# Gate logits from the node products: 16 more columns of centred gate weights in a graph layer with experts

**Profiler page.** One profiled execution on the slowest core, in us unless ns is written; L12 is line 12 of the kernel. 1 busy time (PEld: TensorE's weight loads), 2 busy tenths in 40 slices (PEclk: granted clock), 3 DMA queues, 4 the chain that ended last, 5 costly groups with the idle time before them and its releaser, 6 DMA issues.

```text
span 870.2 us, 16143 instructions
## 1 busy us (share of the span) xinstructions
PE 747.9 (86%) x3804; PEld 408.2 (47%) x3850; DVE 666.3 (77%) x1901; ACT 463.8 (53%) x1338; POOL 486.5 (56%) x482
## 2 busy tenths in 40 slices
PE   0686569999999999999999999999877379999994
PEld 0662234444444444444444444444755356667762
DVE  8999749999999999999999999999662722222220
ACT  0469746666666666666666666666336002222221
POOL 9100177777777777777777777771000024566653
PEclk9998969999999999999999999999997659999998
DMA  9239333344344344344344333353365037655551
GB/s 206 77 96 258 109 82 106 112 130 139 105 127 128 103 127 128 108 133 134 107 134 129 109 108 103 103 107 58 132 208 171 16 121 211 143 105 107 102 102 14
DMA packets 52871, 104.39 MB, mean 120 GB/s; under 512 B 11719, under 2 KB 24219, under 8 KB 52583
## 3 DMA queue, kind: packets, MB, share of 16 engines
q0 software_dynamic: 28560, 65.87, 29.4%
q1 hardware_dynamic: 23721, 37.89, 14.8%
q10 hardware_dynamic: 552, 0.17, 0.1%
HBM read 83.11 MB, written 19.58 MB: 118 GB/s over the span
## 4 chain that ended last, share of the span: by engine, by line
DVE 39%; PE 29%; issue 14%; DVEq 5%; ACT 4%; DMA 3%; another core or an unknown queue 3%; POOL 1%; ACTq 0%; POOLq 0%; SPq 0%
DVE big L1078 7%; PE ps L1555 6%; PE ps L1574 6%; DVE big L1082 5%; DVE big L1076 5%; DVE big L1105 5%; DVE big L1073 5%; PE ps L1412 3%; PE ps L1398 3%; DMA out_dram<-big,sidx 2%; ACT big L763 2%; DVEq L1096 1%; PE ps L1542 1%; DVE big L1060 1%
## 5 line engine op out<-in xcount | busy, mean ns | idle before, releaser
L618 POOL DMA_INDIRECT big<-node_tab,big x185 | 197.3, 1067 | 56.4 <-issue 43.6
L1412 PE MATMUL ps<-big,onehot 128*64 128x256 f32 x1480 | 200.3, 391 | 21.2 <-ACT onehot L812 13.1
L1398 PE MATMUL ps<-wf,big 128*128 128x512 f32 x370 | 201.7, 627 | 2.0 <-DVE big L1051 1.4
L801 ACT ACTIVATE big<-big 128x128 f32<-128x128 f32 x555 | 181.0, 390 | 12.4 <-DVE big L1073 12.3
L1412 PEld LDWEIGHTS ps<-big,onehot 128*64 128x64 f32 x1480 | 93.8, 136 | 157.7 <-issue 112.3
L608 POOL DMA_INDIRECT big<-edge_tab,idx x144 | 136.1, 945 | 43.9 <-issue 24.4
L1105 DVE TENSOR_TENSOR big<-big,ps 128x512 f32 x185 | 125.4, 678 | 1.3 <-DVE big L1105 0.4
L649 POOL DMA_INDIRECT big<-y_tab,eidx x35 | 34.4, 982 | 123.2 <-DVE eidx L1266 112.8
L1078 DVE TENSOR_TENSOR big<-ps,big 128x384 f32<-128x384 f32 x185 | 101.4, 548 | 0.0
L781 ACT COPY big<-ps 128x128 f32<-128x128 f32 x47 | 12.5, 265 | 154.6 <-PE ps L1382 154.6
L608 POOL DMA_INDIRECT big<-edge_tab,idx_all x41 | 39.4, 960 | 91.7 <-DVE idx_all L1040 79.5
(11 more groups left out here) (250 smaller groups left out, 1123.5 us busy)
## 6 DMA issues: line engine op xcount, KB each, us to landing
big<-in_L_ffn_w_dram SPq DMA_DIRECT2D x32, 512.0 KB, 5.0
big<-zero SPq DMA_DIRECT2D x1, 5120.0 KB, 31.2
big<-node_tab,big POOLq DMA_INDIRECT x185, 3.8
edge_tab<-big SPq DMA_DIRECT2D x1, 2380.0 KB
big<-edge_tab,idx POOLq DMA_INDIRECT x144, 2.3
x<-in_x_dram SPq DMA_DIRECT2D x1, 2240.0 KB
node_tab<-big SPq DMA_DIRECT2D x10, 224.0 KB
out_dram<-x SPq DMA_DIRECT2D x10, 224.0 KB
```

Of the source, the lines that this page charges most:

```text
L618: nc.gpsimd.indirect_dma_start(xg[:, slot, :, :].rearrange("p a c -> p (a c)"), None, node_tab, bass.IndirectOffsetOnAxis(ap=rec_u[:, m4, ...
L801: ins = nc.scalar.activation(msg[:, t, 5 + i, :], msg[:, t, 8, :], ACT.Copy, scale=rec[:, m4, t, R_U + i:R_U + i + 1])
L1398: mm(ps[:, t % 2, :], h[:, b, 128 * t:128 * t + 128], wf2[:].rearrange("p g c -> p (g c)"), start=True, stop=False)
L1412: ins = mm(ps[COLS * half:COLS * half + COLS, 2 + t, 256 * part:256 * part + 256], lanes, msg[:, t, 4 * half + 2 * part:4 * half + 2 * par ...
```

**Timings so far.**

| what | value |
|---|---|
| time, median of 3 runs | 875.46 us (875.0 to 876.12) |
| the profiled execution: its own time / its span | 872.0 us / 870.2 us |
| period of one chunk in the node stage (L1158 to L1158) | 4.09 us |
| node stage, 610 to 655 us: busy PE / DVE / ACT | 37.33 / 28.94 / 16.87 us, PE clock 0.98 |
| 655 to 660 us, PE clock | 0.50 |
| 660 to 678 us: busy PE, clock | 18.00 us of 18.00, 0.91 |
| 678 to 686, 686 to 693, 693 to 703 us, PE clock | 0.65, 0.50, 0.50 |
| stores of y_tab, first and last issue | 658.69 and 674.84 us |
| stores of the output rows in the node stage (L505), issue to landing | 4.85 us |
| row indices written (L1266) | 702.63 us |
| ACT copy of 128x128 from PSUM (L781), mean | 0.265 us |

**Reference program.**

```python
def _layernorm(x, axis=-1, eps=1e-05):
    m = jnp.mean(x, axis=axis, keepdims=True)
    v = jnp.var(x, axis=axis, keepdims=True)
    return (x - m) / jnp.sqrt(v + eps)
...
        xs = x[:, :C] @ (W_in2f_s / np.sqrt(C))
        xv = jnp.einsum('nci,cf->nfi', x[:, C:].reshape(n, C, 3), W_in2f_v) / np.sqrt(C)
...
        S = shifted_softplus(S)
        S = S @ (W2_s / np.sqrt(C))
        V = jnp.einsum('nci,cd->ndi', V, W2_v) / np.sqrt(C)
        return jnp.concatenate([S, V.reshape(n, 3 * C)], axis=1)
...
            raw_gates = jax.nn.softmax(jnp.einsum('bnd,de->bne', x, w_gating), axis=-1)
...
    x = x + _L0_gnn_ref(_layernorm(x, axis=-1), ...)
    x = x + _L0_ffn_ref(_layernorm(x, axis=-1)[None], L0_ffn_w_gating, L0_ffn_w1, L0_ffn_w2)[0]
```

**Patch.** Before, the logits were computed from the normalized rows. Now the node products carry them. The input weights and W2 get 16 more columns each: the gate weights with their mean over all 512 rows taken off, and W2 multiplied by these. The product of the first normalized x gives 16 logit columns per part; POOL adds the parts and multiplies by the standard deviation of x. In the node stage the 16 columns of the three vector parts are summed by a reduction and added to those of the scalar part. At the end the two are added, and scaled by the reciprocal deviation after the row maximum is taken off. The rows are normalized and stored to y_tab after the exponential is issued. The transposes of the node stage use three PSUM banks instead of four, and the scalar outputs get bank 3.

```diff
@@ project, first stage (PE, ACT, SP, POOL)
-                    ins = mm(ps[0:P, 4 + b, C * m:C * m + C], xT[:, b, P * m:P * m + P],
-                             (win_s_sb if m == 0 else win_v_sb)[:], start=True, stop=True)
+                    ins = mm(ps[0:P, 4 + b, CW * m:CW * m + CW] if m < 3 else last_part(b), xT[:, b, P * m:P * m + P],
+                             winx[:, m, :], start=True, stop=True)
...
-                nc.scalar.copy(tab_sb[:, b, :], ps[0:P, 4 + b, :]).then_inc(s_tabsb, 1)
+                wait_if(act, s_xwp, c - 1)
+                nc.scalar.copy(tab_sb[:, b, 0:3, :].rearrange("p m d -> p (m d)"), ps[0:P, 4 + b, 0:3 * CW])
+                nc.scalar.copy(tab_sb[:, b, 3, :], last_part(b)).then_inc(s_tabsb, 1)
...
-                sp.dma_start(node_tab[bass.ds(P * c, SPLIT), :], tab_sb[0:SPLIT, b, :]).then_inc(s_tabst[b], 16)
+                sp.dma_start(node_tab[bass.ds(P * c, SPLIT), :].rearrange("p (m d) -> p m d", m=4),
+                             tab_sb[0:SPLIT, b, :, 0:C]).then_inc(s_tabst[b], 16)
...
+            for c in range(NC):
+                pool.wait_ge(s_tabsb, c + 1)
+                g_.tensor_copy(xw_parts[:, c, :, :], tab_sb[:, c % 2, :, C:CW]).then_inc(s_xwp, 1)
...
+            g_.tensor_tensor(xw[:], xw_parts[:, :, 0, :], ln_t[:, 5, :].unsqueeze(2).broadcast_to([P, NC, NE]),
+                             ALU.mult).then_inc(s_xw, 1)
@@ weights, before the edge loop (PE; ACT copies gate_w, w2T and the last result)
+            for k in range(2):
+                nc.tensor.transpose(ps[:, 5, C * (k + 1):C * (k + 2)], w2x[:, k, 0:C], ident[:])
...
+            mm(gate, ident[:], winx[:, :, C:CW], start=True, stop=False)
+            for m in range(4):
+                ins = mm(gate, step_diff[:], winx[:, m:m + 1, C:CW].broadcast_to([C, 4, NE]), start=False, stop=m == 3)
...
+            mm(ps[:, 5, 3 * C:3 * C + NE], w2T[:, 0, :], gate_w[:, 0, :], start=True, stop=True)
+            mm(ps[:, 5, 3 * C + NE:3 * C + 4 * NE], w2T[:, 1, :], gate_w[:, 1:4, :].rearrange("c m e -> c (m e)"),
+               start=True, stop=True).then_inc(s_wwmm, 1)
@@ node stage (PE, DVE)
             def sums_T(c, b):
-                wait_if(pe, s_aTv, c - 1)
-                wait_if(pe, s_aTa, c - 1)
                 for k in range(2):
+                    if k == 0:
+                        wait_if(pe, s_aTa, c - 1)
+                    else:
+                        wait_if(pe, s_aTv, c)
...
-                mm(ps[0:P, 4 + c % 3, 0:C], spT[:, b, :], w2[:, 0, :], start=True, stop=True)
+                wait_if(pe, s_x1, c)
+                mm(ps[0:P, 3, 0:CW], spT[:, b, :], w2x[:, 0, :], start=True, stop=True)
                 for i in range(3):
-                    ins = mm(ps[0:P, 4 + c % 3, C * (i + 1):C * (i + 2)], vT[:, b, i, :], w2[:, 1, :], start=True, stop=True)
+                    ins = mm(ps[0:P, 4 + c % 3, CW * i:CW * (i + 1)], vT[:, b, i, :], w2x[:, 1 + i, :], start=True, stop=True)
...
-                v.tensor_tensor(xc[:, 0:C], xc[:, 0:C], ps[0:P, 4 + c % 3, 0:C], ALU.add)
+                of_v = ps[0:P, 4 + c % 3, 0:3 * CW].rearrange("p (i d) -> p i d", i=3)
+                v.tensor_reduce(lg_v[:], of_v[:, :, C:CW].rearrange("p i e -> p e i"), AX.X, ALU.add).then_inc(s_lgv, 1)
+                v.tensor_tensor(xc[:, 0:C], xc[:, 0:C], ps[0:P, 3, 0:C], ALU.add)
+                dve.wait_ge(s_lgv, c + 1)
+                v.tensor_tensor(lg[:, c, :], lg_v[:], ps[0:P, 3, C:CW], ALU.add)
@@ gating (DVE, ACT; the PE transposes and logit products yn_T, logits, logits_T are gone)
             norm_scales(1)
-            dve.wait_ge(s_sqrt, 3)
-            norm_finish(1)
...
-            twos(dve, NC, logits)
...
-            dve.wait_ge(s_lgT, 1)
-            link(v.tensor_reduce(gs[:, 0, :], lg, AX.X, ALU.max))
-            v.tensor_tensor(g[:, 0, :, :], lg, by_expert(gs[:, 0, :]), ALU.subtract).then_inc(s_gmax, 1)
+            link(v.tensor_tensor(lg[:], lg[:], xw[:], ALU.add))
+            link(v.tensor_reduce(gs[:, 0, :], lg[:], AX.X, ALU.max))
+            link(v.tensor_tensor(g[:, 3, :, :], lg[:], by_expert(gs[:, 0, :]), ALU.subtract))
+            dve.wait_ge(s_sqrt, 3)
+            norm_finish(1)
+            dve.wait_ge(s_norm, 2)
+            v.tensor_tensor(g[:, 0, :, :], g[:, 3, :, :], by_expert(rstd[:]), ALU.mult).then_inc(s_gmax, 1)
...
-            act.wait_ge(s_norm, 2)
+            act.wait_ge(s_gmax, 1)
+            nc.scalar.activation(g[:, 1, :, :], g[:, 0, :, :], ACT.Exp).then_inc(s_gexp, 1)
             def norm_y(c, b, n):
-                wait_if(act, s_ynT, c - 1)
                 wait_if(act, s_yst[b], 32 * n)
...
-            norm_y(0, 0, 0)
-            norm_y(1, 1, 0)
-            ahead(act, NC, norm)
+            twos(act, NC, norm_y)
```

More of the change, by code:

```diff
@@ L56 @@
 NE = 16
+CW = C + NE
 WITHIN = "the smaller of a count of thresholds and the last bucket"
@@ L145, in build @@
         tri = sb("tri", [P, P])
-        ones = sb("ones", [P, P])
+        ones = sb("ones", [128, 128])
         ones3 = sb("ones3", [128, 128], BF16)
-        win_s_sb = sb("win_s_sb", [C, C])
-        win_v_sb = sb("win_v_sb", [C, C])
+        winx = sb("winx", [C, 4, CW])
         wf1 = sb("wf1", [128, HALF, C])
@@ L164, in build @@
         w2_raw = front(C, [2, C])
-        w2 = sb("w2", [C, 2, C])
-        wg = sb("wg", [C, 4, NE])
+        w2x = sb("w2x", [C, 4, CW])
+        gate_w = front(C, [4, NE])
+        w2T = front(C, [2, C])
         x = sb("x", [P, NC, D])
@@ L174, in build @@
         xT = sb("xT", [128, 2, 4 * P])
-        tab_sb = front(P, [2, D])
+        tab_sb = front(P, [2, 4, CW])
+        xw_parts = front(P, [NC, 4, NE])
+        xw = sb("xw", [P, NC, NE])
+        lg = sb("lg", [P, NC, NE])
+        lg_v = sb("lg_v", [P, NE])
         assert NB * 4 * C == 5 * ESLOT
@@ L238, in build @@
         tile_iota = sb("tile_iota", [P, ETILES])
-        lgT = sb("lgT", [NE, NC, P])
         late = carve(part_of_big(EBASE + 11 * ESLOT, 3 * ESLOT))
@@ L353, in build @@
         s_yn = sem("s_yn")
-        s_ynT = sem("s_ynT")
-        s_yT = sem("s_yT")
+        s_xwp = sem("s_xwp")
+        s_xw = sem("s_xw")
+        s_neg = sem("s_neg")
+        s_gatemm = sem("s_gatemm")
+        s_gatew = sem("s_gatew")
+        s_wwmm = sem("s_wwmm")
+        s_ww = sem("s_ww")
+        s_lgv = sem("s_lgv")
         s_yst = [sem(f"s_yst{b}") for b in range(2)]
-        s_lgmm = sem("s_lgmm")
-        s_lg = sem("s_lg")
         s_gmax = sem("s_gmax")
@@ L362, in build @@
         s_lateconst = sem("s_lateconst")
-        s_lgT = sem("s_lgT")
         s_sread = sem("s_sread")
@@ L423, in ahead, with last_part @@
                 step(c, c % 2, c // 2, lambda k, c=c: c + k < count)
+        def last_part(b):
+            return ps[0:P, 0, 320:320 + CW] if b else ps[0:P, 1, 0:CW]
         def each(count, step):
@@ L449, in _ @@
             sp.dma_start(w2_raw[:, 1, :], w2v_in).then_inc(s_win, 16)
-            sp.dma_start(wg[:], wg_in.rearrange("(a f) e -> f a e", f=C)).then_inc(s_win, 16)
             in_two(sp, ea, ea_in.rearrange("(p k) f -> p k f", k=EC), s_eain)
@@ L455, in store_tab @@
                 wait_apart(sp, s_tabsb, c + 1, s_sp_tick)
-                sp.dma_start(node_tab[bass.ds(P * c, SPLIT), :], tab_sb[0:SPLIT, b, :]).then_inc(s_tabst[b], 16)
-                sp.dma_start(node_tab[bass.ds(P * c + SPLIT, P - SPLIT), :], tab_sb[SPLIT:P, b, :]).then_inc(s_tabst[b], 16)
+                sp.dma_start(node_tab[bass.ds(P * c, SPLIT), :].rearrange("p (m d) -> p m d", m=4),
+                             tab_sb[0:SPLIT, b, :, 0:C]).then_inc(s_tabst[b], 16)
+                sp.dma_start(node_tab[bass.ds(P * c + SPLIT, P - SPLIT), :].rearrange("p (m d) -> p m d", m=4),
+                             tab_sb[SPLIT:P, b, :, 0:C]).then_inc(s_tabst[b], 16)
             twos(sp, NC, store_tab)
@@ L488, in _ @@
             sp.wait_ge(s_wprep, 1)
+            sp.wait_ge(s_ww, 1)
+            sp.wait_ge(s_xw, 1)
             for b in range(2):
@@ L586, in _ @@
             g_.tensor_copy(rec_all[:, :, R_DST].bitcast(I32), dst_i).then_inc(s_recw, 1)
-            pool.wait_ge(s_win, 16 * 7)
+            pool.wait_ge(s_win, 16 * 6)
             rest = bf2_raw[:]
@@ L597, in _ @@
             ins.then_inc(s_bf2, 1)
+            for c in range(NC):
+                pool.wait_ge(s_tabsb, c + 1)
+                g_.tensor_copy(xw_parts[:, c, :, :], tab_sb[:, c % 2, :, C:CW]).then_inc(s_xwp, 1)
+            pool.wait_ge(s_xwp, NC)
+            link(g_.tensor_tensor(xw_parts[:, :, 0:2, :], xw_parts[:, :, 0:2, :], xw_parts[:, :, 2:4, :], ALU.add))
+            link(g_.tensor_tensor(xw_parts[:, :, 0, :], xw_parts[:, :, 0, :], xw_parts[:, :, 1, :], ALU.add))
+            pool.wait_ge(s_norm, 1)
+            g_.tensor_tensor(xw[:], xw_parts[:, :, 0, :], ln_t[:, 5, :].unsqueeze(2).broadcast_to([P, NC, NE]),
+                             ALU.mult).then_inc(s_xw, 1)
             def gather_rec(q, m4, n4, n2):
```

(85 more changed lines are left out.)

**Estimate beforehand.** Between the last node products and the expert stage every engine was taken to wait on one serial chain; -20.3 there, +5.3 node chunks, +0.4 stage start, +2.0 first projection, +0.2 node numbers gave -12.4, so 863 us, range 858.5 to 868.5.

**Outcome.** Faster: a run takes 1.6% less time than it did.

The change is faster: 861.17 us (median, 860.39 to 862.31) against 875.23 us (873.27 to 876.12) for the kernel before, a ratio of 0.9836 with a 95% interval of 0.9812 to 0.986. The traced execution after took 861.64 us, with a span of 859.9 us.

A forecast was written before the change was run, and what follows sets the result against it.

The forecast's parts named there:

- The gating: Between last node products and expert stage: dropping the passes brings the row-maximum subtraction from 679.28 to near 658.95, 20.3 us earlier.
- The stores of the normalized rows: Behind the gating: they should land a few us before the row indices are ready, with little slack.
- The rival way: Stores, 4.85 us per buffer, end some 9 us after indices; VectorE adds 1.1 a chunk; about 878 us; slower 0.03.
- The added work in the node stage: Ten node chunks paced by VectorE: reduction, addition and wider output products add 0.53 us a chunk, 5.3 in all.
- The two small VectorE steps: Each node chunk gets a 48-element reduction and a 16-element addition, about 0.2 us each by the smallest PSUM read.
- the wider products: Node chunks: output products have 144 columns instead of 128, about 0.13 us a chunk.
- The start of the node stage: The second transpose now waits for a copy there, costing 0.4 us.
- The two steps for the node numbers: Moved behind the masks, they add 0.2 us.
- The first projection: ScalarE, busy without a gap, sets the 2.42 us period; split table copy 0.77 instead of 0.57, 2.0 over ten chunks.
- The edge loop and the expert stage: Both expected unchanged, since the clock was already at 0.50 in most of the gating.
- The weight products before the edge loop: The new weight products before the edge loop fit under the first record gathers.
- The sum of -12.4 us: Whole kernel: -20.3 + 5.3 + 0.4 + 2.0 + 0.2 = -12.4, so 863 us.

**Why the prediction was right.**

It said 863 us, 858.5 to 868.5, and 861.17 us was measured against 875.23. The main cause is the one forecast: ten passes over the row chunks left the chain between the node products and the experts. From the last addition to x to the row indices the trace before has 49.4 us and the trace after 29.2, so 20.2 us went. With this new gating alone, its logits read from columns of x and nothing paid for them, the kernel took 855.1 us against 875.8. That the time fell so near 863 is in part luck, as the terms show.

- The gating, 20.3 us forecast: 20.2 in the trace. The size was right, but the reading of what bounded the passes was incomplete. The prediction named transposes, copies and logit products. The normalizations, waiting for the stores of their two buffers, ran at nearly the same pace: 3.6 us for two chunks, against 3.49 on TensorE. With the normalization alone put back ahead of the exponential the kernel took 876.5 us, as slow as before (ratio 1.0004, 0.9982 to 1.0025). So moving the logits into the node products gains only when the normalization leaves the chain too: 5.5 us of the 20.2 come from the first and 14.7 from the second.
- The stores of the normalized rows, forecast to land a little before the indices: right. The last is issued at 686.4 us and the indices come at 692.4. The rival way, stores that end 9 us after the indices, did not happen, and its price was misread. It took 4.85 us for the time from a store's issue to its landing, but that row of the trace is four issues in a line, two for each of two chunks, from 618.58 to 623.43. The trace before had the better row: the first store of normalized rows is issued at 658.69, and the normalization that waits for its buffer starts at 661.21, 2.5 us later. In the kernel after it is 2.6 (670.04 to 672.63).
- The added work in the node stage, 0.53 us a chunk and 5.3 in all: over-sized. A chunk grew by 0.30, from 4.09 to 4.39. The two small VectorE steps were counted as 0.2 each, but what follows starts 0.12 and 0.09 us after them; the wider products cost 0.11, near the 0.13 forecast. The last chunk adds some 1 us: TensorE was idle 2.5 us ahead of its last products, the granted clock was 0.50 there, and they took 1.45 us where the chunk before took 0.75. Two of four traces of before have such a last chunk too.
- The start of the node stage, +0.4 forecast, +1.8 measured. With the gate loads issued later or the normalization put back it is 8.70 us against 8.08, so 0.6 belongs to the change. The other 1.2 go with sixteen transposes at a clock of 0.50, 3.4 us instead of 2.0. They also ran slowly in the kernel with the new gating alone, whose node stage is that of before, so they are no cost of the change's own.
- The two steps for the node numbers, moved behind the masks, 0.2 forecast: from the scaled logits to the indices it is 23.5 us instead of 23.35, so 0.1.
- The first projection, 2.0 us forecast for a table copy in two parts: nearly the right sum by a wrong step. ScalarE was not busy without a gap, as the prediction put it; it waited 0.28 us in each of six middle chunks for the transposes, and the longer copy went into that gap. The projection grew by 0.45 us. Instead 1.35 us were lost where GpSimd adds up the new logit columns: three VectorE instructions took 2.13 us instead of 0.78 while these additions ran. No step of the prediction had GpSimd in it.
- Left out: the load of x. The statistics of x started at 19.79 us instead of 17.76; with three of the new loads issued 17 us later they started at 17.00, and the row numbers came 2.06 us earlier. With the normalization put back and the loads early again they started at 21.05. The loads are the likely cause, not a settled one: one of four traces of the kernel before has its statistics at 19.67.
- The edge loop and the expert stage, forecast unchanged: 505.2 us against 504.6 to 505.0, and 167.5 against 167.6 to 169.0. The weight products before the edge loop did hide under the first record gathers.

The sum of -12.4 us stood against -14.1 by the medians and -11.9 by the spans of the trace after and the mean of four traces before. The over-sized chunk work and the missed load of x nearly cancelled. Of the 2.2 us between medians and spans, 1.7 are that the four traced executions of before lie under its median, and 0.5 that the traced one of after lies over its own; what the longer executions of before spend is open.

**What to carry to other kernels.**

Where a pass over chunks is on the chain, look for every limit that paces it: the chain of waits names one engine, and a store-bound buffer of nearly the same pace can stand right behind it. Then removing the named work alone gains little: here 5.5 of 20.2 us, no more than the added work cost, as the kernel was then as slow as before. Moving a transfer that only a later stage needs behind the work that the next stage waits for was worth 14.7 us.

When small work is moved to an idle engine, check what the engine beside it does in that stretch, and what the added loads stand in front of: at places where VectorE and the first load were on the chain, that cost 1.35 us and, if the loads are its cause, about 2.

**What the runs showed of the hardware that was not expected.**

Three GpSimd additions of 0.86, 0.54 and 0.46 us delayed VectorE's single-tensor instructions by 1.35 us in the trace after, and in the kernel with later loads the same three instructions took 2.14 us; with the normalization put back, 2.13.

Granted TensorE clock in the kernel after, by windows (stretch, its length, busy time of PE, PEld, DVE, ACT and POOL, then clock, DMA share and GB/s):

```profile
614.00:615.00 1.00, 0.21 (x2) 0.22 (x3) 0.69 (x1) 0.00 (x0) 0.00 (x0) 1.00 0.00 0
...
616.00:617.00 1.00, 1.00 (x6) 0.78 (x4) 0.64 (x1) 0.57 (x1) 0.00 (x0) 0.50 0.69 180
...
619.00:620.00 1.00, 1.00 (x4) 0.52 (x3) 0.00 (x0) 0.00 (x0) 0.00 (x0) 1.00 0.27 102
...
661.00:662.00 1.00, 1.00 (x5) 1.00 (x6) 0.00 (x0) 0.00 (x0) 0.00 (x0) 0.50 0.63 236
```

At the node stage's start the clock fell to its lower level (1.2 GHz of 2.4) after PE had been busy for 0.63, 0.58, 0.50 and 0.21 of the four microseconds before 615, and at 619 it was full again; the last line is the last chunk's products. In the four traces of before the same sixteen transposes, behind the same idle times of 0.79 and 1.3 us, took 1.97 us at full clock. So the same pattern of work met both levels in different executions.
